# Three layer normalisations: Pool waits until the rows are split, the squares go to ScalarE by halves

### What does this kernel compute?

```python
def _layer_norm(x, scale, offset):
    mu = jnp.mean(x, axis=-1, keepdims=True)
    var = jnp.var(x, axis=-1, keepdims=True)
    return (x - mu) * jax.lax.rsqrt(var + LN_EPS) * scale + offset

def _forward(x, xf_1, xf_2, ...):
    res = x
    h = _layer_norm(x, ln1_scale, ln1_offset)
    x = res + _cross_attention(h, xf_1, wq1, bq1, wk1, ...)
    res = x
    h = _layer_norm(x, ln2_scale, ln2_offset)
    x = res + _cross_attention(h, xf_2, wq2, bq2, wk2, ...)
    h = _layer_norm(x, ln_mlp_scale, ln_mlp_offset)
    h = jax.nn.gelu(h @ w_fc1 + b_fc1, approximate=False) @ w_fc2 + b_fc2
    return x + h
...
x = _L0_xattn_ref(x, ctx_2048, mask_BxS2_bf1, ...)     # 16 heads of 16, ahead of _forward
x = _L1_xattn_ref(x, ctx_2048, ctx_2048, ...)          # _forward above, 16 heads of 128
```

### Which lines change?

VectorE centres in two halves. ScalarE squares each half as it is ready, in its order behind the weights and the context splits that already stand there. TensorE sums each half into its own PSUM bank, and VectorE adds the two with EPS. Pool does the power first and then waits for both low halves of the rows before its first weight split.

```diff
--- before.py
+++ after.py
@@ -216,13 +216,13 @@
             "tr", "p_hi", "p_lo", "pv", "o_low_ready", "o_ready", "o_t", "o_back",
             "w_hi", "w_lo", "dk_ready", "prod_ready", "u_ready", "oh_hi", "oh_lo", "dv_ready",
             "m1", "h1_hi", "h1_lo", "gelu_done", "m2", "qe_act", "qe_dve",
-            "x_ready", "ln_pe", "ln_dve", "ln_pow", "h_hi", "h_lo", "ht_ready",
+            "x_ready", "ln_pe", "ln_dve", "ln_sq", "ln_pow", "h_hi", "h_lo", "ht_ready",
             "small_dve", "fix_v", "small_pe", "small_dma",
             "out_done",
         )
         s = {n: sem(n) for n in names}
 
-        LN_V = 6
+        LN_V = 7
         N_CONST = 15
         lb_d = io["lb_d"]
         pb_d = io["pb_d"]
@@ -614,7 +614,7 @@
                     split_cx(r, b + 1)
 
             def norm(n):
-                pool.wait_ge(s["ln_dve"], LN_V * n + 3)
+                pool.wait_ge(s["ln_dve"], LN_V * n + 4)
                 pool.tensor_tensor(rs4, rs4, mhalf[0:QC, 0:NQ // QC], ALU.pow).then_inc(s["ln_pow"], 1)
 
             def whole_h(n, offset):
@@ -635,7 +635,9 @@
                         pool.tensor_tensor(dk_raw[:, slot, 0:P], dk_raw[:, slot, 0:P], dk_raw[:, slot, P:2 * P],
                                            ALU.subtract).then_inc(s["dk_ready"], 1)
                 if kind != "o":
+
                     norm(i - 1 if kind == "a" else 2)
+                    pool.wait_ge(s["h_lo"], DH * (i if kind == "a" else 3))
                 for n in range(NS - 1):
                     step(n, 0, n)
                 if kind == "a":
@@ -930,14 +932,14 @@
                 for e in range(DH):
                     mm = pe.matmul(ps[:, 0, 0:NQ], mean_w[:, :], xt[:, e, :], start=e == 0, stop=e == DH - 1)
                 mm.then_inc(s["ln_pe"], 1)
-                pe.wait_ge(s["ln_dve"], LN_V * n + 2)
-                for c in range(NQ // QC):
-                    for e in range(DH):
-                        mm = pe.matmul(ps[0:QC, 1, c:c + 1], sq[:, e, QC * c:QC * (c + 1)], mean_w[:, 0:1],
-                                       start=e == 0, stop=e == DH - 1)
-                mm.then_inc(s["ln_pe"], 1)
-
-                pe.wait_ge(s["ln_dve"], LN_V * n + 4)
+                for e in range(DH):
+                    pe.wait_ge(s["ln_sq"], DH * n + e + 1)
+                    for c in range(NQ // QC):
+                        mm = pe.matmul(ps[0:QC, 1 + 2 * e, c:c + 1], sq[:, e, QC * c:QC * (c + 1)], mean_w[:, 0:1],
+                                       start=True, stop=True)
+                    mm.then_inc(s["ln_pe"], 1)
+
+                pe.wait_ge(s["ln_dve"], LN_V * n + 5)
                 pe.matmul(ps[:, 2, 0:NQ], mean_w[0:QC, :], diag.rearrange("p c q -> p (c q)"), start=True, stop=True)\
                     .then_inc(s["ln_pe"], 1)
                 pe.wait_ge(s["h_lo"], DH * (n + 1))
@@ -1270,7 +1272,10 @@
 
             def norm(n, offset):
                 for e in range(DH):
-                    act.wait_ge(s["ln_dve"], LN_V * n + 5 + e)
+                    act.wait_ge(s["ln_dve"], LN_V * n + e + 1)
+                    act.activation(sq[:, e, :], xc[:, e, :], ACT.Square).then_inc(s["ln_sq"], 1)
+                for e in range(DH):
+                    act.wait_ge(s["ln_dve"], LN_V * n + 6 + e)
                     act.activation(hs[:, 0, e, :], ht[:, e, :], ACT.Identity, bias=offset[:, e:e + 1])\
                         .then_inc(s["h_hi"], 1)
 
@@ -1613,13 +1618,15 @@
             def norm(n, scale, offset):
 
                 k = LN_V * n
-                dve.wait_ge(s["ln_pe"], 3 * n + 1)
-                dve.tensor_tensor(xc, xt[:, :, :], ps[:, 0:1, 0:NQ].to_broadcast([P, DH, NQ]), ALU.subtract)\
-                    .then_inc(s["ln_dve"], 1)
-                dve.wait_ge(s["ln_dve"], k + 1)
-                dve.tensor_tensor(sq, xc, xc, ALU.mult).then_inc(s["ln_dve"], 1)
-                dve.wait_ge(s["ln_pe"], 3 * n + 2)
-                dve.tensor_scalar(rs4, ps[0:QC, 1, 0:NQ // QC], EPS, None, ALU.add).then_inc(s["ln_dve"], 1)
+                dve.wait_ge(s["ln_pe"], 4 * n + 1)
+                for e in range(DH):
+                    dve.tensor_tensor(xc[:, e, :], xt[:, e, :], ps[:, 0, 0:NQ], ALU.subtract).then_inc(s["ln_dve"], 1)
+                dve.wait_ge(s["ln_pe"], 4 * n + 2)
+                dve.tensor_copy(rs4, ps[0:QC, 1, 0:NQ // QC]).then_inc(s["ln_dve"], 1)
+                dve.wait_ge(s["ln_pe"], 4 * n + 3)
+                dve.wait_ge(s["ln_dve"], k + 3)
+                dve.scalar_tensor_tensor(out=rs4, in0=ps[0:QC, 3, 0:NQ // QC], scalar=EPS, in1=rs4,
+                                         op0=ALU.add, op1=ALU.add).then_inc(s["ln_dve"], 1)
                 dve.wait_ge(s["ln_pow"], n + 1)
 
                 dve.scalar_tensor_tensor(out=diag,
@@ -1628,7 +1635,7 @@
                                          scalar=float(D),
                                          in1=rs4.rearrange("p (c o) -> p c o", o=1).to_broadcast([QC, NQ // QC, QC]),
                                          op0=ALU.mult, op1=ALU.mult).then_inc(s["ln_dve"], 1)
-                dve.wait_ge(s["ln_pe"], 3 * n + 3)
+                dve.wait_ge(s["ln_pe"], 4 * n + 4)
                 for e in range(DH):
                     dve.scalar_tensor_tensor(out=ht[:, e, :], in0=xc[:, e, :], scalar=scale[:, e:e + 1],
                                              in1=ps[:, 2, 0:NQ], op0=ALU.mult, op1=ALU.mult)\
```

### Where does the old version spend its time?

The page is one execution under the profiler, slowest core; times in us unless marked ns, Lnnn a source line. Parts: engine busy times, 40 slices in busy tenths (PEclk is TensorE's granted clock), DMA queues, the critical chain, the costliest instruction groups (busy, mean ns, idle before and its releaser), DMA issues.

```text
span 1908.4 us, 32668 instructions
## 1 busy us (share of the span) xinstructions
PE 1722.0 (90%) x9942; PEld 1471.8 (77%) x9942; DVE 1255.7 (66%) x2517; ACT 1016.6 (53%) x1857; POOL 476.9 (25%) x333
## 2 busy tenths in 40 slices
PE   3798888896699999999999987899999999999896
PEld 2677777785578888888888866778888888888775
DVE  5577777776776666576666656956667656666574
ACT  2476666665355555555555545545555555545452
POOL 4446665531440110110110114511011011011032
PEclk8799999998799999999999988999999999999998
DMA  7776676662240110110110112421011011010021
GB/s 231 187 170 171 165 178 167 172 147 65 78 145 1 64 64 5 59 64 32 32 64 32 33 36 67 100 90 65 2 63 64 28 36 64 32 32 1 2 68 54
DMA packets 114096, 149.50 MB, mean 78 GB/s; under 512 B 25640, under 2 KB 99880, under 8 KB 114024
## 3 DMA queue, kind: packets, MB, share of 16 engines
q1 hardware_dynamic: 112680, 142.42, 27.0%
q10 hardware_dynamic: 1344, 6.19, 1.0%
HBM read 108.28 MB, written 3.42 MB: 59 GB/s over the span
## 4 chain that ended last, share of the span: by engine, by line
PE 66%; DVE 6%; issue 5%; ACT 3%; POOL 1%; DMA 1%; DVEq 0%; PEld 0%; SPq 0%; ACTq 0%; PEldq 0%; POOLq 0%
PE ps L895 16%; PE ps L662 10%; PE ps L664 10%; PE ps L663 10%; PE ps L897 8%; PE ps L865 7%; PE ps L876 1%; DVE neg L1434 1%; ACT prob L1079 1%; PE ps L744 1%; DVE pt L1364 1%; POOL cx L631 1%; PE ps L761 1%; DMA ar<-in_wk 1%; DVE rr L1560 0%
## 5 line engine op out<-in xcount | busy, mean ns | idle before, releaser
L895 PE MATMUL ps<-cx,rr 128*128 128x512 f32 x1344 | 484.7, 403 | 15.7 <-DVE rr L1560 13.9
L1230 ACT ACTIVATE rr<-ps 128x512 fp32r<-128x512 f32 x336 | 198.9, 598 | 351.8 <-PE ps L865 351.8
L897 PE MATMUL ps<-cx,rr 128*128 128x256 f32 x1344 | 374.8, 279 | 0.0
L895 PEld LDWEIGHTS ps<-cx,rr 128*128 128x128 f32 x1344 | 252.4, 188 | 74.5 <-issue 19.3
L662 PE MATMUL ps<-ct,rr 128*128 128x500 f32 x672 | 281.7, 419 | 6.6 <-ACT ar L1214 6.6
L1560 DVE TENSOR_TENSOR rr<-ps,rr 128x512 fp32r<-128x512 f32 x336 | 231.5, 690 | 56.2 <-ACT rr L1230 40.7
L664 PE MATMUL ps<-ct,rr 128*128 128x500 f32 x672 | 262.4, 390 | 0.0
L663 PE MATMUL ps<-ct,rr 128*128 128x500 f32 x672 | 261.4, 389 | 0.0
L1582 DVE SCALAR_TENSOR_TENSOR o_row<-ps,rinv,o_low 128x256 f32<-128x256 f32 x112 | 54.1, 483 | 309.8 <-ACT o_low L1246 309.8
L897 PEld LDWEIGHTS ps<-cx,rr 128*128 128x128 f32 x1344 | 253.9, 189 | 0.0
L1534 DVE TENSOR_REDUCE mx<-ps 128x1 f32<-128x500 f32 x336 | 226.8, 676 | 13.0 <-PE ps L664 5.6
(11 more groups left out here) (185 smaller groups left out, 3200.9 us busy)
## 6 DMA issues: line engine op xcount, KB each, us to landing
raw_t<-in_ctx_t SPq DMA_DIRECT2D x24, 1500.0 KB, 6.4
k<-khl SPq DMA_DIRECT2D x192, 187.5 KB
raw<-in_ctx SPq DMA_DIRECT2D x24, 1408.0 KB
raw<-stat_scratch ACTq DMA_DIRECT2D x7, 750.0 KB, 3.9
ar<-in_wq SPq DMA_DIRECT2D x32, 128.0 KB, 3.6
ar<-in_wk SPq DMA_DIRECT2D x32, 128.0 KB, 3.9
ar<-in_wv SPq DMA_DIRECT2D x32, 128.0 KB, 2.3
ar<-in_wo SPq DMA_DIRECT2D x32, 128.0 KB, 2.1
```

Source lines behind the costliest of these rows:

```text
L895: pe.matmul(ps[:, 6, :], pt[0:n, 0, c, :], cx[0:n, c, :], start=c == 0, stop=False, skip_group_check=True)
L897: mm = pe.matmul(ps[:, 6, 0:D], pt[0:n, 1, c, :], cx[0:n, c, 0:D], start=False, stop=c == CH - 1, skip_group_check=True)
L1230: act.activation(pt[:, 0, GRP * k:GRP * (k + 1), :], ps[:, 3 + k, :].rearrange("p (c q) -> p c q", q=P), ACT.Copy)\
```

### How fast was the old version?

| | before |
|---|---|
| median of 3 runs (lowest to highest) | 1904.28 us (1902.22 to 1908.08) |
| profiled execution: time / span | 1910.16 / 1908.4 us |
| busy share PE, DVE, ACT, POOL | 90%, 66%, 53%, 25% |
| chain that ended last: PE, DVE, issue, ACT, POOL | 66%, 6%, 5%, 3%, 1% |
| mean granted TensorE clock | 0.962 |
| centring L1617 in the three norms, start | 487.7, 1179.2, 1867.6 us |
| L1625 (`diag`), shortest / median / longest | 4122 / 4964 / 7620 ns |

### Did it help?

Change in run time: +0.95%.

| | before | after |
|---|---|---|
| median (lowest to highest) | 1904.39 us (1899.80 to 1911.19), 6 runs | 1923.43 us (1921.02 to 1929.58), 6 runs |
| ratio after / before | | 1.0095, 95% interval 1.0074 to 1.0116 |
| profiled execution: time / span | 1910.16 / 1908.4 us | 1922.56 / 1920.8 us |
| mean granted TensorE clock | 0.962 | 0.964 |

The change makes the kernel slower by 0.95%, 18 to 19 us. The spans of the two profiled executions differ by 12.4 us only, since stages that the change doesn't touch vary too: the first norm starts at 485.86 us before and at 481.92 after, and from the first attention's extra-key product to the second norm the profile of after is 3.2 us shorter.

A forecast was written before the change was run, and what follows sets the result against it. TensorE has nothing else to do during the three norms, so the chain of norm steps was taken to count fully: 1904.3 + 7.0 + 4.0 = 1915.3 us. Predicted 1915, range 1908 to 1922, chance of slower 0.75.

The forecast's parts named there:

- The diagonal on VectorE: In the three norms, the outer product with the identity (L1625) would take about 0.7 us with Pool idle, gaining 14.6 us.
- ScalarE's queue: In each norm, squares wait behind weight copies, context copies or Gelu table; broadcast product starts 1.8, 4.9, 0.3 us later, +7.0.
- its starting points: Squares start when ScalarE's earlier work ends: at 497.96, 1190.97 and 1873.08 us in the three norms.
- the stretch from the first square to the broadcast product: In each norm: squares, column sums, addition, power, outer product and hand-overs, 4.5 us in all.
- the second half of the column sums: In each norm, TensorE's sums still to be made after the two squares, 0.9 us.
- The squares and the steps behind the sums: In each norm: two squares 1.3 us; then addition 0.2, power 1.05, outer product 0.7; hand-overs 0.35.
- The first product would wait for Pool's first weight split: After each norm, Pool's split comes behind the split rows: 1.24 us plus a hand-over, three times, +4.0 us.
- Later splits still keep ahead of TensorE, nearly.: After the first product, Pool's further weight splits would not hold TensorE up; no time was added.
- The way to the other side: If ScalarE squared right after the centring: 14.6 us kept less 4 for Pool's later split, about 1893 us.

### Why the direction was right and the size too small

**The main cause, shown.** The squares were moved from VectorE, where they followed the centring at once, to a place in ScalarE's order behind three weight copies that wait for DMA, and behind the context copies or the Gelu table. They start 12.0, 13.4 and 7.0 us after the mean products, with which a norm begins, and the power, which waits for them, ends 10.0, 10.3 and 4.8 us later than before. TensorE has nothing to do meanwhile. When nothing but the order on ScalarE was changed, squares first, the kernel took 1902.62 us and not 1923.43 (ratios to before 0.9980 and 1.0095). The other part of the change, Pool's wait, costs nothing in sum: added alone to the kernel before it gave 1904.63 us (ratio 0.9990), and taken out of the changed kernel it gave 1935.20 (ratio 1.0155).

**The diagonal on VectorE would fall from 7.6, 5.0 and 4.1 us to about 0.7, a gain of 14.6 us.** Right: 0.63 us each. Shown by adding only Pool's wait to the kernel before: 0.62 to 0.63 us there too.

**ScalarE's queue would eat this gain and 7.0 us more.** The mechanism was right, and its starting points nearly: 12.1, 13.6 and 7.3 us after the mean products by the trace of before, 12.0, 13.4 and 7.0 measured. Mis-sized was the stretch from the first square to the broadcast product, taken as 4.5 us; it took 5.8 to 5.9 in each norm. The step that failed is the term of 0.9 us for "the second half of the column sums". From the end of the squares to the end of the sums it took 2.7 us in each norm (in the first, ScalarE was done with both squares at 494.96, and the sums ended at 497.69). The term was half of 16 sums in 1.73 us, a row at full clock, and it took the first half to be over when the second square ended. Neither held. With the squares put first on ScalarE the sums ran at full clock, and still ended 1.3 us after the squares (487.58 to 488.89): eight sums take 0.87 us and a square about 0.5, so the first half was not yet over. The other 1.4 us is the clock: after the longer idle time it was 0.50, and both halves took 3.15 us together. The squares and the steps behind the sums came out 0.3 and 0.2 us below their terms. The broadcast product started 3.0, 6.0 and 1.3 us later than before, in sum 10.3 and not 7.0.

**The first product would wait for Pool's first weight split, 1.24 us and a hand-over, 4.0 us in all.** Mis-sized: from the broadcast product to the first product the three norms grew by 2.3, 2.3 and 1.4 us over their 4.65, 6.1 in sum. That this is Pool's wait is shown: without it the changed kernel was back at 4.65 in each norm. The duration came from the third norm, where VectorE is idle beside it. In the two attention stages the split stands beside VectorE's context split, and both are stretched: 2.15 us instead of 1.24, and 3.37 us for two instructions that before took 2.30. The page SBUF — State Buffer of the Trainium skill ("Who interferes with whom") says that a VectorE instruction with two SBUF inputs contends with a Pool instruction that reads SBUF, over a shared pair of ports that is an exclusive lock. These durations fit that: 2.15 is 1.24 plus 0.9 of waiting, about what was left of a VectorE instruction of 1.19 us that had begun 0.16 us earlier.

**"Later splits still keep ahead of TensorE, nearly."** This hid 2.8 us. From the first product to the attention the two attention stages grew by 1.4 and 1.3 us; in the MLP, where there is no context split, nothing was added. TensorE ran its first products at half clock for longer (in the first norm's stage, products of 0.57 us until 4.9 us after the first; before until 3.5 us after it). The growth goes with Pool's wait: the distance was 43.9 and 45.7 us before, 43.8 and 45.0 with the squares moved and no wait, 45.3 and 46.3 with the wait alone, 45.3 and 47.1 with both. Which of the later waits for Pool and VectorE make it up is not shown.

**The sum.** 10.3 + 6.1 + 2.8 is 19.1 us with unrounded terms, as measured; the forecast was 7.0 + 4.0 + 0 = 11.0, 1915 us with an upper end of 1922, and the median came out at 1923.43. All three steps missed to the same side, by 3.3, 2.1 and 2.8 us.

**The way to the other side**, squares right after the centring, was put at 1893 us. Built, it took 1902.62. The 14.6 us of the diagonal are not kept. ScalarE's weight and context copies become the next limit: the high half of the rows stands behind them too, and VectorE waits for it 2.45 us in the first norm and 4.10 in the second. And Pool's later split, priced at 4 us, costs some 9 (the 6.1 and 2.8 above).

### What carries over to other kernels?

Before work is moved to an "idle" engine, look at what stands ahead of it in that engine's program order and what those instructions wait for: ScalarE was half idle, but its idle time there was waiting for DMA, and the squares then had to sit it out. A chain that becomes longer while TensorE waits is to be costed with TensorE's durations at the lower clock, and a step on Pool with what VectorE does at that same moment. Where an instruction takes many times what its size tells, the instructions of the other engine beside it are the first thing to read; keeping Pool still for a few us brought 7.62 down to 0.63.

### What did the runs show of the hardware?

A single VectorE instruction lost not one turn against Pool but seven. In both kernels where Pool had work ready, the diagonal (L1625 before, 112x448 elements, two SBUF inputs, both broadcast) took 4.1 to 7.6 us, 0.63 alone, and in the first norm it ended 0.48 us after the last of seven back-to-back Pool instructions that ran at their usual durations. Had it waited only for the Pool instruction that ran when it started, it would have lost some 1.2 us. In the second norm of before it lost five turns: it ended at 1190.62, 0.47 us after the fifth Pool instruction, and the sixth took 0.85 us instead of 0.46:

```profile
1190.09 0.85 POOL L635 TENSOR_TENSOR spare<-spare 128x128 f32<-128x128 f32 x1
```

VectorE's context split, by contrast, did alternate with Pool instruction by instruction (3.37 us for two instead of 2.30, and Pool's next instruction 1.41 us instead of 0.46). What decides when VectorE gets its turn, the form of its inputs or the timing of Pool's instructions, was not tried and stays open; the form alone does not, since the same instruction lost seven turns in one norm and five in another.
